# Centring, a short convolution and one residual sum as products with constant matrices on TensorE

### What is the reference?

```python
x = x + linear_attention_block(layernorm(x))   # RMS norm, convolution, decayed scans, gated FFN
x = x + moe(layernorm(x))                       # 8 experts of rank 64, 2 of them per sequence
x = x + softmax_attention(layernorm(x))         # 16 heads of 8, relative positions
x = x + moe(layernorm(x))

# in linear_attention_block
h = rmsnorm(x, norm1_w)
conv = depthwise_conv(h, conv_w, 4 taps, causal) + conv_b
local = silu(conv) @ pw_w.T
q, k, v = split(h @ qkv_w.T);  q = elu(q) + 1;  k = elu(k) + 1
o = q * scan(k * v) / max(sum_head(q * scan(k)), 1e-6)
g = sigmoid(o @ out_gate_w.T + b);  attn = (g * o + (1 - g) * v) @ out_proj_w.T
x = x + gmix * local + (1 - gmix) * attn        # gmix = sigmoid([local, attn] @ gate_w.T)
x = x + ffn(rmsnorm(x, norm2_w))
```

### What was edited?

Three pieces of work move to TensorE. A matrix "identity minus 1/128" replaces the matrix of 1/128 in the norms before the first, second and fourth block, so that the product is the centred activation itself, in PSUM; ScalarE squares it from there and VectorE scales it from there. The convolution becomes four accumulating products per sequence with diagonal matrices of the taps. The residual of the first block is added by a product with the identity into the bank that still holds the output projection. The identity is built earlier on GpSimd; GpSimd's first residual sum into X waits for the RMS scaling of the FFN's input. The diff, cut to its core:

```diff
+        taps = early("taps", [P, TAPS, D])
...
+            pool.memset(ident[:, :], 1.0).then_inc(S["const_p1"], 1)
+            pool.wait_ge(S["const_p1"], 1)
+            pool.affine_select(out=ident[:, :], in_=ident[:, :], compare_op=ALU.is_ge, fill=0.0, base=0, pattern=[[-1, P]],
+                               channel_multiplier=1).then_inc(S["const_p1"], 1)
+            pool.wait_ge(S["const_p1"], 2)
+            pool.affine_select(out=ident[:, :], in_=ident[:, :], compare_op=ALU.is_ge, fill=0.0, base=0, pattern=[[1, P]],
+                               channel_multiplier=-1).then_inc(S["const_ready"], 1)
...
-            pool.wait_ge(S["w_in"], 32)
-            for k in range(TAPS):
-                at = TAPS - 1 - k
-                for b in range(POOL_CONV):
-                    if k == 0:
-                        pool.wait_ge(S["h"], b + 1)
-                        pool.tensor_scalar(C[:, b, :], H[:, b, at:at + SEQ], w("conv_w")[:, at:at + 1], w("conv_b"),
-                                           ALU.mult, ALU.add).then_inc(S["c0"], 1)
-                    else:
-                        pool.wait_ge(S[f"c{k - 1}"], b + 1)
-                        pool.tensor_scalar(gated_B[:, b, :], H[:, b, at:at + SEQ], w("conv_w")[:, at:at + 1], None,
-                                           ALU.mult).then_inc(S[f"t{k}"], 1)
-                for b in range(POOL_CONV):
-                    if k:
-                        pool.wait_ge(S[f"t{k}"], b + 1)
-                        pool.tensor_tensor(C[:, b, :], C[:, b, :], gated_B[:, b, :], ALU.add).then_inc(S[f"c{k}"], 1)
-
-            for b in range(NB):
-                pool.wait_ge(S["rstd"], b + 1)
-                pool.wait_ge(S["h"], b + 1)
-                pool.tensor_tensor(XN[:, b, :], XN[:, b, :], T1[:, b, :], ALU.mult).then_inc(S["xn_a"], 1)
-            for b in range(NB):
-                pool.wait_ge(S["att"], b + 1)
-                pool.wait_ge(S["xn_a"], b + 1)
-                pool.tensor_tensor(XN[:, b, :], ATT[:, b, :], XN[:, b, :], ALU.add).then_inc(S["mx_3"], 1)
...
                     pool.wait_ge(S[ready], count + b + 1)
+                    if n == 0:
+                        pool.wait_ge(S["h"], 2 * NB)
                     pool.tensor_tensor(X[:, b, :], X[:, b, :], XN[:, b, :], ALU.add).then_inc(S["pre"], 1)
...
+                        pe.wait_ge(S["centre"], 1)
                     elif n == 3:
                         pe.wait_ge(S["xo"], BLOCKS)
                     else:
                         pe.wait_ge(S["x2"], b + 1)
-                    pe.matmul(bank(half, b), averager[:, :], X[:, b, :], start=True, stop=True).then_inc(S["mean"], 1)
+                    pe.matmul(bank(half, b), centre[:, :], X[:, b, :], start=True, stop=True).then_inc(S["mean"], 1)
...
             project(1, w("qkv")[:, D:2 * D], hidden, ("h", 0), "k_mm")
-            project(0, w("qkv")[:, 2 * D:3 * D], hidden, ("h", 0), "v_mm")
+            project(0, w("qkv")[:, 2 * D:3 * D], hidden, ("h", 0), "v_mm", ("xn_a", 0))
             project(1, w("qkv")[:, 0:D], hidden, ("h", 0), "q_mm", ("k_act", 0))
+            pe.wait_ge(S["taps"], TAPS)
+            pe.wait_ge(S["pad_h"], 1)
+            for b in range(NB):
+                pe.wait_ge(S["v_act"], b + 1)
+                for k in range(TAPS):
+                    m = pe.matmul(bank(0, b), taps[:, k, :], H[:, b, k:k + SEQ], start=(k == 0), stop=(k == TAPS - 1))
+                m.then_inc(S["conv_mm"], 1)
             pe.wait_ge(S["const_ready"], 4 + 2)
             project(1, head_sum[:, :], lambda b: SQ[:, b, :], ("qk", 0), "den")
-            project(0, w("out_gate"), lambda b: Q[:, b, :], ("o_2", 0), "og_mm", ("v_act", 0))
+            project(0, w("out_gate"), lambda b: Q[:, b, :], ("o_2", 0), "og_mm", ("silu", 0))
             project(0, w("pw"), lambda b: C[:, b, :], ("silu", 0), "local", ("sig", 0))
-            project(1, w("out_proj"), lambda b: Q[:, b, :], ("og_3", 0), "at_mm")
+            for b in range(NB):
+                pe.wait_ge(S["og_3"], b + 1)
+                pe.matmul(bank(1, b), w("out_proj"), Q[:, b, :], start=True, stop=False, skip_group_check=True).then_inc(S["at_mm"], 1)
             for b in range(NB):
                 pe.wait_ge(S["loc"], b + 1)
                 pe.wait_ge(S["att"], b + 1)
                 pe.matmul(bank(0, b), w("mix")[:, 0:D], LOC[:, b, :], start=True, stop=False)
                 pe.matmul(bank(0, b), w("mix")[:, D:2 * D], ATT[:, b, :], start=False, stop=True).then_inc(S["mix_mm"], 1)
+            for b in range(NB):
+                pe.matmul(bank(1, b), ident[:, :], XN[:, b, :], start=False, stop=True, skip_group_check=True).then_inc(S["mx_3"], 1)
             mean_square(1)
...
-                    act.wait_ge(S["dev"], NB * n + b + 1)
-                    act.activation(SQ[:, b, :], XN[:, b, :], ACT.Square).then_inc(S["sq"], 1)
+                    act.wait_ge(S["mean"], NB * n + b + 1)
+                    act.activation(SQ[:, b, :], bank(half, b), ACT.Square).then_inc(S["sq"], 1)
...
             elu(lambda b: bank(1, b), SQ, "q_mm", "q_r", "q_e")
-            for b in range(NB):
-                if b < POOL_CONV:
-                    act.wait_ge(S[f"c{TAPS - 1}"], b + 1)
-                else:
-                    act.wait_ge(S[f"d{TAPS - 1}"], b - POOL_CONV + 1)
-                act.activation(C[:, b, :], C[:, b, :], ACT.Silu).then_inc(S["silu"], 1)
+            function(ACT.Silu, lambda b: C[:, b, :], lambda b: bank(0, b), ("conv_mm", 0), "silu", bias=w("conv_b"))
...
-            def layer_norm(n, half, meanwhile=None):
-                for b in range(NB):
-                    dve.wait_ge(S["mean"], NB * n + b + 1)
-                    dve.tensor_tensor(XN[:, b, :], X[:, b, :], bank(half, b), ALU.subtract).then_inc(S["dev"], 1)
-                if meanwhile:
-                    meanwhile()
-                for b in range(NB if n else 0):
+            def layer_norm(n, half, done="xn"):
+                for b in range(NB):
                     dve.wait_ge(S["rstd"], NB * n + b + 1)
-                    dve.tensor_tensor(XN[:, b, :], XN[:, b, :], T1[:, b, :], ALU.mult).then_inc(S["xn"], 1)
-
-            def rms_scale(root, ready, weight, to):
+                    dve.tensor_tensor(XN[:, b, :], bank(half, b), T1[:, b, :], ALU.mult).then_inc(S[done], 1)
+
+            def rms_scale(root, src, ready, weight, to):
                 for b in range(NB):
                     dve.wait_ge(S[ready], b + 1)
-                    dve.scalar_tensor_tensor(out=to(b), in0=XN[:, b, :], scalar=w(weight), in1=root[:, b, :],
+                    dve.scalar_tensor_tensor(out=to(b), in0=src(b), scalar=w(weight), in1=root[:, b, :],
                                              op0=ALU.mult, op1=ALU.mult).then_inc(S["h"], 1)
...
-            layer_norm(0, 0)
+            dve.wait_ge(S["const_ready"], 5)
+            dve.tensor_tensor(centre[:, :], ident[:, :], averager[:, :], ALU.subtract).then_inc(S["centre"], 1)
             dve.wait_ge(S["w_in"], 32)
-            rms_scale(RH, "rinv", "norm1", lambda b: H[:, b, TAPS - 1:TAPS - 1 + SEQ])
-
-            for b in range(POOL_CONV, NB):
-                dve.wait_ge(S["h"], b + 1)
-                dve.tensor_scalar(C[:, b, :], H[:, b, TAPS - 1:TAPS - 1 + SEQ], w("conv_w")[:, TAPS - 1:TAPS], w("conv_b"),
-                                  ALU.mult, ALU.add).then_inc(S["d0"], 1)
-            for k in range(1, TAPS):
-                at = TAPS - 1 - k
-                for b in range(POOL_CONV, NB):
-                    dve.wait_ge(S[f"d{k - 1}"], b - POOL_CONV + 1)
-                    dve.scalar_tensor_tensor(out=C[:, b, :], in0=H[:, b, at:at + SEQ], scalar=w("conv_w")[:, at:at + 1], in1=C[:, b, :],
-                                             op0=ALU.mult, op1=ALU.add).then_inc(S[f"d{k}"], 1)
+            for k in range(TAPS):
+                dve.tensor_scalar(taps[:, k, :], ident[:, :], w("conv_w")[:, k:k + 1], None, ALU.mult).then_inc(S["taps"], 1)
+            rms_scale(RH, lambda b: bank(0, b), "rinv", "norm1", lambda b: H[:, b, TAPS - 1:TAPS - 1 + SEQ])
+            layer_norm(0, 0, "xn_a")
...
-            combine(of(XN), of(XN), of(KV), ALU.add, "x1", ("mx_3", 0), ("mx_2", 0))
-            rms_scale(T1, "rinv_2", "norm2", of(C))
+            combine(of(XN), lambda b: bank(1, b), of(KV), ALU.add, "x1", ("mx_3", 0), ("mx_2", 0))
+            rms_scale(T1, of(XN), "rinv_2", "norm2", of(C))
...
-            layer_norm(1, 1, attention_constants)
+            attention_constants()
+            layer_norm(1, 1)
```

More of the change, by code:

```diff
@@ L31 @@
 TAPS = 4
-POOL_CONV = 2
 INTER = 352
@@ L115, in hybrid_block @@
         averager = sb("averager", [P, D])
+        centre = sb("centre", [P, D])
         ident = sb("ident", [P, P])
@@ L187, in hybrid_block @@
         names = """x_in bias_in w_in decay_in tab_in relk_out relk_rows relv_all rk_in rv_in const_ready const_p1 decay_e decay_1 decay_2 decay_3 decay_bc
```

(45 more changed lines are left out.)

### What does the profiler show before the change?

How to read it: one execution, slowest core, us unless ns; L and a number is a source line. 1 busy time by engine, 2 the same in 40 slices (tenths; PEclk the granted TensorE clock), 3 DMA queues, 4 the chain that set the end, 5 groups by cost and what they waited for, 6 DMA issues and landing times.

```text
span 680.2 us, 22670 instructions
## 1 busy us (share of the span) xinstructions
PE 588.6 (87%) x9948; PEld 362.8 (53%) x9948; DVE 460.3 (68%) x1007; ACT 351.8 (52%) x802; POOL 372.5 (55%) x366
## 2 busy tenths in 40 slices
PE   5614969939779999999999899999999999999737
PEld 2201424334456656576665667656666776655615
DVE  1799864365778765777776677877677787666263
ACT  3853573313465554556655465565646665555040
POOL 4691380032676766656668565577766666555030
PEclk9777899969999999999999999999999999999977
DMA  7032000000001111000011100101110000000001
GB/s 175 0 91 97 1 4 0 0 1 0 1 1 35 33 47 36 2 5 24 12 49 34 34 3 4 33 18 34 39 28 3 4 3 2 3 3 2 4 0 62
DMA packets 6209, 15.80 MB, mean 23 GB/s; under 512 B 1002, under 2 KB 1064, under 8 KB 5856
## 3 DMA queue, kind: packets, MB, share of 16 engines
q1 hardware_dynamic: 5664, 14.18, 6.7%
q0 software_dynamic: 448, 0.17, 0.6%
HBM read 12.48 MB, written 1.90 MB: 21 GB/s over the span
## 4 chain that ended last, share of the span: by engine, by line
PE 80%; DVE 12%; ACT 4%; issue 3%; DMA 1%; SPq 0%; DVEq 0%
PE ps L552 17%; PE ps L537 13%; PE ps L505 10%; PE ps L593 9%; PE ps L576 7%; PE ps L406 2%; PE ps L602 2%; PE ps L609 2%; PE ps L391 2%; PE ps L423 2%; PE ps L455 2%; PE ps L394 2%; PE ps L460 2%; PE ps L456 2%; DVE QVK L849 1%
## 5 line engine op out<-in xcount | busy, mean ns | idle before, releaser
L371 POOL TENSOR_TENSOR PROB<-PROB,inv_sum 128x512 f32<-128x512 f32 x256 | 262.0, 1040 | 163.0 <-DVE inv_sum L1046 163.0
L795 ACT ACTIVATE PROB<-ps,neg_max 128x512 f32<-128x512 f32 x256 | 174.4, 684 | 92.4 <-DVE neg_max L1042 92.3
L1042 DVE TENSOR_REDUCE neg_max<-ps 128x1 f32<-128x512 f32 x256 | 172.8, 678 | 5.3 <-PE ps L537 3.8
L1052 DVE COPY PT<-ps 128x512 f32<-128x512 f32 x128 | 88.5, 691 | 87.4 <-PE ps L552 84.8
L552 PE MATMUL ps<-ident,PROB 128*128 128x128 f32 x1024 | 139.9, 279 | 3.8 <-DVE PT L1052 1.4
L552 PEld LDWEIGHTS ps<-ident,PROB 128*128 128x128 f32 x1024 | 110.7, 141 | 56.8 <-POOL PROB L371 30.0
L802 ACT ACTIVATE PT<-ps 128x512 f32<-128x512 f32 x128 | 76.0, 594 | 102.6 <-PE ps L552 101.6
L537 PE MATMUL ps<-RK,QR 64*32 64x512 f32 (+11 forms) x2048 | 97.5, 485 | 0.0
L537 PEld LDWEIGHTS ps<-RK,QR 64*32 64x32 f32 x2048 | 31.3, 106 | 56.6 <-issue 53.0
L576 PE MATMUL ps<-PT,RV 128*32 128x64 f32 x3328 | 54.4, 220 | 7.1 <-issue 4.6
L1046 DVE RECIPROCAL inv_sum<-row_sum 128x1 f32<-128x1 f32 x256 | 40.3, 157 | 29.3 <-ACT PROB L795 29.3
(11 more groups left out here) (178 smaller groups left out, 622.0 us busy)
## 6 DMA issues: line engine op xcount, KB each, us to landing
XN<-q_all SPq DMA_DIRECT2D x48, 128.0 KB
RV<-relv_all SPq DMA_DIRECT2D x1, 2560.0 KB, 13.1
WL<-weights_in SPq DMA_DIRECT2D x1, 1060.0 KB, 11.3
X<-x_in SPq DMA_DIRECT2D x4, 256.0 KB, 4.0
out<-X SPq DMA_DIRECT2D x4, 256.0 KB, 2.5
q_all<-QB SPq DMA_DIRECT2D x3, 256.0 KB, 2.0
W<-weights_in SPq DMA_DIRECT2D x1, 708.5 KB, 12.8
RK<-relk_all SPq DMA_DIRECT2D x2, 256.0 KB
```

Of the source, the lines that this page charges most:

```text
L371: pool.tensor_tensor(prob, prob, inv_sum[:, n % 2, r:r + 1].to_broadcast([P, SEQ]), ALU.mult).then_inc(S["norm"], 1)
L795: act.activation(PROB[:, n % 2, r, :], ps[:, bank_of(n, r), :], ACT.Exp, bias=neg_max[:, n % 2, r:r + 1], accum_out=row_sum[:, n % 2, r:r ...
L1042: dve.tensor_reduce(neg_max[:, n % 2, r:r + 1], ps[:, bank_of(n, r), :], AX_X, ALU.max, negate=True).then_inc(S["max"], 1)
L1052: dve.tensor_copy(PT[:, t // 2 % SLOTS, :, r, P * (t % 2):P * (t % 2 + 1)], ps[:, 2 * PAIRS[n % 3][2] + r % 2, :].rearrange("p (c q) -> p ...
```

### How fast was the old version?

| | |
|---|---|
| median of three executions | 680.02 us |
| profiled execution, its own time | 682.11 us |
| its span in the profile | 680.2 us |
| mean granted TensorE clock | 0.954 of full speed |
| busy over the span: TensorE, VectorE, ScalarE, GpSimd | 588.6, 460.3, 351.8, 372.5 us |
| granted clock, 22 to 41 us | 0.86 |
| granted clock, 54 to 67 us | 0.76 |
| granted clock, 67 to 89 us | 0.89 |
| granted clock, 97 to 126 us | 1.00 |
| last exponential of k on ScalarE ends | 31.2 us |
| product of the denominator on TensorE (L406 on SQ) | 53.69 to 59.52 us |
| product of the output gate on TensorE (L406 on QVK) starts | 66.58 us |
| first RMS scaling before the FFN on VectorE (L842, in the chain of waits) | 1.70 us |
| last four residual sums of GpSimd (L342) | 654.59 to 660.79 us |

### Faster or slower?

The kernel now needs 2.5% less time.

The kernel after took 662.14 us (median of six, 658.56 to 663.58) against 679.37 us for the kernel before (six, 678.07 to 680.46): a ratio of 0.9747, 95% interval 0.9724 to 0.9771, which is 17.2 us less (15.6 to 18.8). The profiled execution after was the shortest of its six, 658.56 us with a span of 656.8, and that of before took 682.11 us, more than any of its six, so the two traces differ by 23.4 us, and some of that is chance.

The account below looks back on a forecast made before the run. Until about 63 us one dependent chain, mostly VectorE's, was taken to bound the part changed. Savings of 9.4 + 1.2 + 0.3 + 4.0 = 14.9 us gave 665.2 us, range 661.5 to 669.5.

Parts of the forecast that it names:

- the main mechanism: First norm to denominator: VectorE's SBUF operations stretch beside GpSimd's convolution, four scans 8.00 us against 4.56 with GpSimd idle.
- the convolution's: Stage up to the denominator: without VectorE's and GpSimd's convolution halves the chain arrives about 9.4 us earlier.
- the norms': Two norms on the path: scaling from PSUM beside GpSimd's residual sums falls from 4.63 to about 2.6 us; 4.0 gained.
- the 1.2 us for the output gate: Before the output gate TensorE idles 4.6 us, not 7; half the product's 2.5 us low-clock loss is regained.
- The convolution hidden on TensorE: 16 TensorE products take 13.8 us without a gap; the denominator's product ends at 52.7 us, when VectorE comes for it.
- The way in which the kernel would have become slower: TensorE convolves at the low clock, 16 products at 1.7 us: denominator about 66 us, kernel 683 us; chance of slower 0.04.
- The second RMS norm: Second RMS norm: identity products delay it 0.7 us, first scaling falls from 1.70 to about 0.7; net 0.3 us gained.
- centring by product: Norms with centring: gains nothing by itself, since TensorE's own mean and variance products end last there.
- The attention loop keeps its length: Attention loop: no change in its length from the edit.

### Why was the prediction right, and where it was not?

The forecast was 665.2 us (661.5 to 669.5), 14.9 us less; measured were 662.14 and 17.2 us less. The time lay in the range and the main mechanism was right, but the terms were further off than their sum: the convolution's was 1.5 us too small and the norms' 1.5 too large, which cancels by luck; the 1.2 us for the output gate are not shown; and about 4.3 us in the attention loop were missing.

**The main cause: GpSimd's work slowed VectorE's on the chain.** The forecast put 9.4 us on the stage from the first RMS norm to the denominator, because four products k times v took 4.63 us and four scans 8.00 while GpSimd convolved, against 4.56 for the same scans later. In the traces that stage went from 40.7 us to 29.8, 10.9 less: 3.8 because k begins earlier after the RMS scaling (11.2 to 7.45 us), 2.6 up to the scans, and 4.5 from their start to the denominator. (In a second trace of the old kernel the stage took 40.7 us again; in the two variants of the new one that leave it alone, 29.8 and 30.3.) With the convolution alone put back the kernel took 675.2 us, 13.1 more. Most of it is contention: with GpSimd made to do its old work again into scratch, the new kernel took 669.5 us, 7.3 more, with the products back at 4.63 and the scans at 7.79 us, and the stage 6.7 us longer; with VectorE's half of the convolution back instead, the stage grew by 2.5 us and the time by 1.8, within the noise, and its six multiply-adds took 4.06 us where they had taken 6.95 beside GpSimd. VectorE's operations that read one operand from PSUM stayed at 2.48 us beside a busy GpSimd. The Trainium skill, "SBUF — State Buffer", section "Who interferes with whom", says that an instruction of VectorE with two inputs in SBUF contends with GpSimd's reads, and one with at most one such input does not, outside certain modes. The trace agrees, with 4.63 against 2.48 us.

**The convolution hidden on TensorE: right.** Forecast were 13.8 us with no gap; it took 13.90, and the denominator's product ended at 48.68 us with VectorE at it since 48.19. The way in which the kernel would have become slower, the convolution at the 1.2 GHz clock, did not come: the granted clock was 1.00 over the 13.90 us, and each of the 16 products took 0.87 us.

**The second RMS norm: right in size. The output gate: not shown.** The four identity products were to delay the second norm by 0.7 us and its first scaling to fall from 1.70 to about 0.7: it fell to 0.76, and 0.5 us net was gained, where 0.3 was forecast. The gate's product was to gain 1.2 us, as TensorE would stand idle for less time before it and get more of the clock. It went from 6.23 to 5.40 us in the two first traces, but took 5.79 us in a second trace of the old kernel and 6.17 in a variant of the new one that is the same up to there, so that differences of 0.8 us come by chance and no gain of the change is shown.

**Two norms at 2.0 us each: too large.** The scaling did fall from 4.63 to 2.48 us, and centring by product gained nothing by itself. But VectorE then reaches the gates while GpSimd has more of its residual sums still to do, and a comparison of 32 values takes 1.22 us where it took 0.33. Net 1.3 us a norm, 2.5 and not 4.0. With both norms put back the kernel took 664.0 us, 1.9 more and within the noise, but its trace has the scaling at 4.63 us and the comparison at 0.34 again. With GpSimd's sums held back until the gates are done the comparison fell to 0.21 us and the scan behind it from 1.19 to 0.16, 2.0 us less in each norm; the time was 658.2 us, 4.0 less, at the edge of the noise. The forecast looked for what GpSimd slows before the change and not for what would newly stand beside it.

**"The attention loop keeps its length": wrong, and the largest miss.** The loop's instructions are the same, but from first to last row maximum it took 448.3 and 448.9 us in two traces of the old kernel and 443.2 in the new. The reason is the 20 products that TensorE's program has more: added to the old kernel with their results thrown away, they brought its loop to 442.8 us and its time from 678.1 to 674.4 us, a ratio of 0.9936 (0.9902 to 0.9970), about 4.3 us. Ahead of the loop the idle products gained nothing (40.7 us for the convolution's stage, 34.2 against 34.1 in the second trace of the old kernel for the next), and from 200 to 600 us the granted clock is 1.00 in all three traces, so the clock is not the reason. The old kernel's loop has pauses in which TensorE waits for nothing that the profile shows, 5.0 us in five; with 80 more instructions ahead of it (40 matmuls and 40 weight loads) 0.9 us in one is left, and the work of steps 12 to 14 takes 17.1 us and not 18.9. The pauses sit at fixed products of TensorE's program, and all 23 in nine traces begin 0.8 to 2.4 us after the start of an instruction packet; the pages of both kernels list 79 of these packets, 1.29 MB, so 16 KB each. That ties them to the fetching of instructions, but no run moved the packets alone, and 1.4 of the loop's 5.5 us are not in such pauses. The Trainium skill, "Runtime: NRT & Kernel Launch", section "Instruction fetch mechanics", says that each engine's instructions are refilled in blocks of 16 KiB, 256 instructions, and that crossing one is mostly hidden; the size agrees with the packets, and so does mostly hidden, with five pauses at 73 packets of the old kernel's loop. That a pause comes from such a transfer is argued and not shown.

The terms as measured, 10.9 us for the convolution's stage, 0.5 for the second RMS norm, 2.5 in the norms and about 4.3 (2.0 to 6.7) for the twenty products, make 18.2; the 17.2 us measured reach from 15.6 to 18.8. The two first traces differ by 23.4 us because the old one was long and the new one short: the landing of the input (6.2 to 9.5 us over all traces) and the first norm (12.1 to 13.8 us) give 3.1 of it by chance, the gate's product 0.8.

### What carries over to other kernels?

Work on GpSimd that nobody waits for can still lie on the critical path: look for groups of VectorE with two operands in SBUF whose mean is longer beside GpSimd than elsewhere in the same trace, and move either the work or one operand (into PSUM) away; then look for which small operations come to stand beside GpSimd next. TensorE had room for 20 products of 0.86 us because the stage's chain was VectorE's, so price a move by the engine whose wait ends last there. And where TensorE's program is thousands of instructions long, products added ahead of a part can change that part by a few us though nothing reads them: compare an unchanged part of both traces, step by step, and take a second trace of the same kernel, before a gain is credited to the idea.

### What did the runs show of the hardware?

- Slowing beside GpSimd is the same for tiny operations: a scan over 4x8 values took 1.19 us beside GpSimd's sums and 0.16 without, a comparison 1.22 and 0.21. The 1.0 us lost each time is several times VectorE's own and nearer to the length of one of GpSimd's operations (1.27 us in the mean).
- VectorE's multiply-add with both tensors in SBUF took 0.68 us alone (4.06 for six) and 1.16 beside GpSimd (6.95 for six).
- Twenty useless products made a kernel 0.64% faster (0.30 to 0.98%) with 448.3 and 448.9 us of loop against 442.8.
- TensorE's pauses without a visible cause came at the same products of its program in two traces of one kernel (1965th, 4227th, 4855th, 9002nd), 0.25 to 1.8 us each, and all 23 of nine traces within 2.4 us behind the start of an instruction packet.
